# First layer's score-maximum items dealt behind single products of the shared experts, and unit matrix products into unused PSUM banks where TensorE waits

## What was changed

It does two things. First, in `experts` the loop over the shared experts is cut finer: one up product (4 instead of 8 matmuls) is followed by 3 items, one down product of a row tile (2 of the 8 into which the two runs are cut) by 2 items; 4*3 + 8*2 = 28 items are dealt there, as before. VectorE's additions of the shared result come two at a time, after every second row tile. Second, `keep_busy` issues n matmuls of the unit matrix with itself, spread to 512 columns (f16), into PSUM banks that hold nothing at that time, at fixed places of all four layers, some of them behind a wait that is new there.

```diff
-AHEAD = 7
+UP_ITEMS, DOWN_ITEMS = 3, 2
...
+def keep_busy(pe, m, place, n):
+    columns = place.shape[1]
+    moving = m.ident_h[:, :].unsqueeze(1).broadcast_to([P, columns // P, P])
+    for _ in range(n):
+        pe.matmul(place, m.ident_h[:, :], moving, start=True, stop=True, skip_group_check=True)
...
# attention_operands (first and fourth layer), tensor
                 routing.tensor_ranks(pe, 0)
+                pe.wait_ge(taken, 2 * NT)
+                keep_busy(pe, m, m.ps[:, 3, :], 7)
             if isinstance(routing, PairRouting):
                 pe.wait_ge(taken, 2 * NT)
                 routing.tensor_sums(pe)
...
                 if isinstance(routing, PairRouting):
                     routing.tensor_spread(pe, i)
+            if isinstance(routing, PairRouting):
+                pe.wait_ge(stored, NT - 1)
+                keep_busy(pe, m, m.ps[:, 4, :], 8)
+            if isinstance(routing, Routing):
+                keep_busy(pe, m, m.ps[:, 3, :], 7)
...
# operands_and_gated (second layer), tensor; BUSY_AT = 24
+                if n == BUSY_AT:
+                    pe.wait_ge(taken, 2 * NT)
+                    keep_busy(pe, m, m.ps[:, 0, :], 7)
                 up(n)
...
+            keep_busy(pe, m, m.ps[:, 0, :], 9)
             down(NQ - 1)
...
# experts (first layer)
-        ahead = 4 * AHEAD
+        ahead = 4 * UP_ITEMS + NT * DOWN_ITEMS
         rest = len(mp.items) - ahead
-        mp.share_out([(("shared", i), AHEAD, (4, 6)) for i in range(4)] +
+        mp.share_out([(("up", n), UP_ITEMS, (4, 6)) for n in range(2 * NC)] +
+                     [(("down", t), DOWN_ITEMS, (4, 6)) for t in range(NT)] +
                      [(("tiles", i, p), rest / (4 * pairs + 4), (4, 6)) for i in range(pairs + 1) for p in range(4)], 1)
...
-            up(0, 0)
-            up(0, 1)
-            mp.tensor_share(pe, ("shared", 0))
-            up(1, 0)
-            up(1, 1)
-            mp.tensor_share(pe, ("shared", 1))
-            down(0)
-            mp.tensor_share(pe, ("shared", 2))
-            down(1)
-            mp.tensor_share(pe, ("shared", 3))
+            for n in range(2 * NC):
+                up(*divmod(n, E_SH))
+                mp.tensor_share(pe, ("up", n))
+            for t in range(NT):
+                down(t)
+                mp.tensor_share(pe, ("down", t))
...
             mp.vector_start(dve)
-            mp.vector_share(dve, ("shared", 0))
-            mp.vector_share(dve, ("shared", 1))
-            add(0)
-            mp.vector_share(dve, ("shared", 2))
-            add(1)
-            mp.vector_share(dve, ("shared", 3))
+            for n in range(2 * NC):
+                mp.vector_share(dve, ("up", n))
+            for t in range(NT):
+                mp.vector_share(dve, ("down", t))
+                if t % 2 == 1:
+                    add(t - 1)
+                    add(t)
...
# mixing layer (third), tensor
+            if begun:
+                keep_busy(pe, m, m.ps[:, 4, :], 12)
             ffn_up(0)
...
             ffn_up(7)
+            pe.wait_ge(r_kept, NC * KD)
+            keep_busy(pe, m, m.ps[:, 4, :], 11)
             for t in range(NT):
                 out(t)
...
             ffn_up(8)
+            pe.wait_ge(third.stored, 1)
+            keep_busy(pe, m, m.ps[:, 4, :], 6)
             ffn_up(9)
             for t in range(NT):
                 mix_gate(t)
+            pe.wait_ge(gated, 5)
+            keep_busy(pe, m, m.ps[:, 4, :], 6)
             ffn_up(10)
...
             ffn_down(1)
+            if begin:
+                pe.wait_ge(coming.stored, NT // 2)
+                keep_busy(pe, m, m.ps[:, 4, :], 10)
...
# PairRouting.tensor_sums (fourth layer)
         pe.transpose(m.ps[0:2, 0, 0:P], f.red[:, 0:2], m.ident[:, :]).then_inc(self.maxes_turned, 1)
+        keep_busy(pe, m, m.ps[:, 3, :], 9)
         pe.wait_ge(self.ones_set, 1)
         pe.wait_ge(self.maxes_spread, 1)
         pe.matmul(m.ps[:, 1, 0:2], f.ones[0:2, :], f.diag[0:2, :], start=True, stop=True).then_inc(self.maxes_all, 1)
+        keep_busy(pe, m, m.ps[:, 3, :], 11)
         pe.wait_ge(self.sums, 1)
```

## The program it belongs to

```python
# attention: 16 heads of 16 channels, causal
scores = jnp.einsum('bhqd,bhkd->bhqk', q, k) / norm
scores = jnp.where(causal, scores, mask_value)
attn = jax.nn.softmax(scores, axis=-1)
out = jnp.einsum('bhqk,bhkd->bhqd', attn, v)
# feed-forward: 2 shared experts, and the best 2 of 16 routed ones
sh_mid = jax.nn.gelu(jnp.einsum('th,ehd->ted', xt, Wsh_up), approximate=False)
shared_out = jnp.einsum('ted,edh->th', sh_mid, Wsh_down)
probs = jax.nn.softmax(xt @ W_router, axis=-1)
top_v, top_i = jax.lax.top_k(probs, K_TOP)
rt_mid = jax.nn.gelu(jnp.einsum('th,ehd->ted', xt, Wrt_up), approximate=False)
routed_out = jnp.einsum('ted,edh->th', rt_mid * gate[:, :, None], Wrt_down)
```

## Baseline

| quantity | before |
|---|---|
| time, median of 3 runs (lowest to highest) | 4179.28 us (4177.04 to 4180.97) |
| the profiled execution's own time, and its span in the trace | 4183.61 us, 4181.9 us |
| mean granted TensorE clock, share of full speed | 0.934 |
| TensorE busy (matmuls) | 3558.0 us, 85% |
| VectorE busy | 2660.4 us, 64% |
| ScalarE busy | 1793.2 us, 43% |
| VectorE maxima of scores (line 760, first and fourth layer), 768 instructions | 697.2 us busy |

### Profiler output for the unedited kernel

How to read it: one execution, slowest core, us unless ns; L and a number is a source line. 1 busy time by engine, 2 the same in 40 slices (tenths; PEclk the granted TensorE clock), 3 DMA queues, 4 the chain that set the end, 5 groups by cost and what they waited for, 6 DMA issues and landing times. The chain is left out here.

```text
span 4181.9 us, 62076 instructions
## 1 busy us (share of the span) xinstructions
PE 3558.0 (85%) x23244; PEld 2158.6 (52%) x23244; DVE 2660.4 (64%) x5896; ACT 1793.2 (43%) x2806; POOL 812.9 (19%) x1018
## 2 busy tenths in 40 slices
PE   6887888778788889898867988987988988998898
PEld 3434335244474563736525666665744753663672
DVE  6767758578575674757656546545755765665765
ACT  2362552734745455464543443443045036126216
POOL 3012120121130110302102322321311311220220
PEclk8998989989899999999987999998998999999999
DMA  6413314124400000000010000002000000000000
GB/s 200 130 44 106 102 63 141 51 84 130 133 31 6 26 1 31 1 6 26 1 64 26 31 6 26 31 6 79 1 6 26 1 1 31 1 1 31 1 1 11
DMA packets 147083, 177.06 MB, mean 42 GB/s; under 512 B 16385, under 2 KB 123393, under 8 KB 146689
## 3 DMA queue, kind: packets, MB, share of 16 engines
q1 hardware_dynamic: 139008, 153.81, 11.6%
q0 software_dynamic: 6144, 16.79, 1.2%
q10 hardware_dynamic: 1632, 2.49, 0.2%
HBM read 126.40 MB, written 51.38 MB: 43 GB/s over the span
## 5 line engine op out<-in xcount | busy, mean ns | idle before, releaser
L760 DVE TENSOR_REDUCE arena<-ps 128x2 f32<-128x1024 f32 (+3 forms) x768 | 697.2, 952 | 109.8 <-PE ps L728 99.3
L952 ACT ACTIVATE arena<-ps 128x1024 f32<-128x1024 f32 (+3 forms) x768 | 572.9, 814 | 179.9 <-PE ps L867 176.1
L952 ACT ACTIVATE attention<-ps 128x1024 f32<-128x1024 f32 (+3 forms) x384 | 286.5, 811 | 211.3 <-PE ps L867 211.3
L884 PE MATMUL ps<-arena 128*17 128x512 f32 (+3 forms) x3072 | 337.1, 512 | 4.9 <-DVE arena L1036 4.9
L1036 DVE TENSOR_TENSOR arena<-arena,tri 128x256 f32<-128x256 f32 x512 | 209.1, 423 | 194.3 <-ACT arena L952 190.0
L2617 ACT ACTIVATE arena<-ps 128x256 f32<-128x256 f32 x192 | 63.6, 381 | 612.4 <-PE ps L2559 574.4
L867 PE MATMUL ps<-arena 64*128 64x512 f16 (+3 forms) x1536 | 246.7, 342 | 87.6 <-ACT arena L952 64.6
L884 PE MATMUL ps<-attention,live 128*33 128x512 f32 (+3 forms) x1536 | 289.3, 500 | 0.0
L867 PEld LDWEIGHTS ps<-arena 64*128 64x128 f16 x1536 | 70.7, 93 | 422.6 <-ACT arena L952 350.5
L728 PE MATMUL ps<-arena 64*128 64x512 f16 (+3 forms) x1536 | 234.1, 331 | 30.8 <-DVE arena L760 29.9
L1208 PE MATMUL ps<-gated_parts,weight_parts 128*128 128x256 f32 x1536 | 211.0, 291 | 46.2 <-DVE operands L1305 46.2
(11 more groups left out here) (333 smaller groups left out, 6985.6 us busy)
## 6 DMA issues: line engine op xcount, KB each, us to landing
arena<-w_experts SPq DMA_DIRECT2D x128, 256.0 KB, 3.4
acc<-sums SPq DMA_DIRECT2D x16, 1024.0 KB, 5.7
x_next<-sums SPq DMA_DIRECT2D x16, 1024.0 KB, 8.3
arena<-slots_x SPq DMA_DIRECT2D x32, 512.0 KB, 4.6
slots_y<-arena SPq DMA_DIRECT2D x32, 512.0 KB, 4.3
sums<-acc SPq DMA_DIRECT2D x24, 512.0 KB, 2.9
making<-basis SPq DMA_DIRECT2D x16, 768.0 KB, 6.7
slots_x<-arena SPq DMA_DIRECT2D x1, 4096.0 KB, 29.2
```

Source lines behind the costliest of these rows:

```text
L760: dve.reduce_max(a.mp[:, 2 * j:2 * j + 2, qt, c], out[:, :, 0:w], AX.X).then_inc(self.pair_out, 1)
L884: last = pe.matmul(m.ps[width * hh:width * hh + w, unit % 2, q0:CH], a.v[:, kt, vh, :], a.p[:, (pairs * n + hh // 2) % ring, hh % 2, q0:CH ...
L952: act.activation(a.p[:, v % ring, :, q0:CH], m.ps[:, b:b + 2, q0:CH], ACT.Exp, scale=HD ** -0.5).then_inc(exped, 1)
```

## Timing with the edit

The kernel now needs 1.6% less time.

| quantity | before | after |
|---|---|---|
| time, median (lowest to highest) | 4180.12 us (4177.04 to 4181.86) | 4116.35 us (4114.44 to 4120.02) |
| ratio, 95% interval | | 0.9843 (0.9831 to 0.9856) |
| span of the profiled execution | 4181.9 us | 4116.2 us |
| mean granted clock | 0.934 | 0.957 |

The kernel became 64 us faster. The forecast was 4114 us.

A forecast was written before the change was run, and what follows sets the result against it. The prediction took TensorE and VectorE to bound the first layer's shared experts in turn. Dealing, 40 us, plus unit products, about 25 us, made 65 us off the 4180.12 us kernel: 4114 us, 4076 to 4148 in 8 of 10 cases.

The forecast's parts named there:

- The forecast of the dealing: First layer's shared experts: cutting undivided products so two items cover each gives 10 us a batch, 40 us for four.
- The forecast of the unit products: Waits in all layers: each clock fall avoided gives 1 to 3 us, one or two a batch; about 25 us.
- The strongest way to end slower: Unit products outlast waits, delaying routing and normalisation; scatter or routed tiles absorb first layer's gain; about 4195 us; slower 0.03.

## Review

### Why the total came out right and its two terms did not

**The main cause.** Two thirds of the gain is TensorE's clock behind waits, which the unit products hold up; the rest is the finer dealing. With the unit products alone the kernel took 4124.84 us instead of 4178.39; with the dealing alone 4152.22; with both 4116.35 against 4180.12. When the unit products were cut from 512 columns to 16 in the changed kernel, with every wait and instruction kept, it took 4158.79 us: 42 of the 64 us were gone, and what was left is about what the dealing alone brings. The 24 products of the third layer that took 5.75 us behind full unit products took 8.51 us again, as before the change, and the mean granted clock of that layer's mixing fell from 0.98 back to 0.92. By stage the changed kernel gained 34.0 us in the first layer's experts (27.1 with the dealing alone), 20.1 in the third layer's mixing and 11.4 in the second layer's projection and gated products; gains and losses of up to 4.5 us in the other stages cancel.

**The forecast of the dealing, 40 us, was too high.** It said that VectorE idles some 15 us a batch during the shared experts' undivided products of 3.7 to 6.5 us, and that cutting these so that two items of score maxima cover each gives back 10 us a batch. The mechanism was right: from the first of these products to the first of the routed tiles, VectorE idled 18.3 of 44.9 us in the second batch, and with the dealing alone 8.7 of 36.5 us. That stretch gained 33.6 us over four batches, 8.4 each; a part of it is the clock, which was 0.94 there instead of 0.80. The step that failed was to end the account there. After the last item TensorE now waits 2.2 us for VectorE's last addition, and 2.1 us into the routed tiles the clock falls to 0.50 for 10.2 us: with the dealing alone the tiles took 332.8 us over four batches where they had taken 326.3. So the stage gained 27.1 us and the kernel 0.9941 (0.9924 to 0.9957), 18 to 32 us. Ten unit products in that wait brought the tiles of the changed kernel from 335.6 to 320.8 us. Two small figures were off as well: an up product at full clock, put at 1.85 us or less, measured 1.95 to 1.98, and a full-width item, put at about 1.1 us, measured 1.22.

**The forecast of the unit products, 25 us, was too low by half.** It took 1 to 3 us for each fall of the clock avoided and one or two falls a batch over twelve batches, which spans 12 to 72 us, and put the term in the lower part of that. It named two waits, of 3.6 and 3.9 us; the unit products fill two a batch in the second layer (3.1 and 3.7 us), four in the third (6.3, 3.9, 2.7 and 3.1) and three in the fourth (3.2, 3.7 and 2.4). With the unit products alone, the clock records of the traces show 23 falls fewer in the second layer's projection, the third layer's mixing and the fourth layer's operands and experts, about two a batch, and these stages took 44 us less, 1.9 us for each. So the size of a fall was right and their number was at the upper end. The first layer's experts, which the term did not count, gave another 9.4 us. In one batch of the third layer four runs of products became shorter: 8.51 to 5.75 us, 8.86 to 7.17, 2.58 to 2.11 and 9.22 to 7.17, 7 us in sum; the second layer gave about 3 us a batch. Alone, the unit products brought 0.9875 (0.985 to 0.990), 42 to 63 us.

**That 4114 us was so close to 4116.35 was luck.** The dealing was put 14 us too high and the unit products 29 us too low, and the forecast added the two, which together fall 16 us short of their sum.

**The strongest way to end slower came about only in small part.** It said that unit products outlast the waits and hold back the chains behind them. At most places the next product started no later: a wait of 3.94 us in the third layer is 3.94 us still, with 2.55 us of unit products in it. But the unit products ahead of a new block of the program held it up. From the last product before to the first behind it took 6.7 us instead of 6.3 between batches of the third layer, 3.3 instead of 2.4 ahead of the fourth layer's experts and 2.2 to 2.8 instead of 2.2 ahead of the first layer's, and within the fourth layer's routing 3.9 instead of 3.7. With unit products of 16 columns at the same places these times were as before the change. In sum the products start about 7 us later over the whole kernel.

**The parts do not add.** 26 us for the dealing alone and 54 us for the unit products alone make 80; together they gave 64 us. The first layer's experts nearly add (27.1 and 9.4 against 34.0). The difference is mostly in the fourth layer, whose instructions the dealing does not touch: 1338.4 us before, 1327.6 with the unit products alone, 1340.2 with both, 1328.7 when the wait behind the shared experts was filled as well. Without that layer's unit products the changed kernel was no slower (0.9825, 0.9809 to 0.9842, against 0.9843, 0.9831 to 0.9856). The unit products start the products behind them 1.0 us a batch later there, with either dealing. Where the clock falls in that layer differs between kernels with the same fourth layer; what decides it was not found. So 16 of the 30 us that the filled wait gained also stay unexplained.

### What to carry to other kernels

Where TensorE binds behind a wait, look at the granted clock of the products behind it, not only at the wait: here a few products of full width into a bank that nobody reads took a third off the next run (8.51 to 5.75 us) without shortening the wait at all. Not every stage answers to the clock: the first layer's operand stage took 186.6 to 190.3 us in all seven kernels, at mean clocks of 0.82 to 0.96 in its batches. Keep such products shorter than the wait, above all ahead of a new block. Deal small work behind the smallest whole product, so that the engine it feeds runs dry less (VectorE idled 6.8 us instead of 18.3). Then follow the seam that the new order makes, here a wait of 2.2 us that cost more in the tiles behind it than it lasted.

### What the runs showed of the hardware

In this kernel a fall of the clock cost less than half of the time at the lower level. In the third layer's mixing stage the clock went from 0.921 over 633.0 us to 0.976 over 612.8 us, 71 us less at 1.2 GHz; 20.1 us were gained. Part of the low-clock time was waiting: TensorE was busy in 70.9 of 100.5 us at the lower level before and in 19.2 of 29.2 us after, 52 us less, half of which is 26. The Trainium skill, "TensorE: Matmul & The Clock Gate", section Terms, puts the penalty at the throttled time times the share of the clock that is missing. By that rule the 71 us would be worth about 35 us, an estimate from that page; the 20.1 us measured are less.

The same 24 matmuls of the third layer took 8.51 us behind a wait of 6.3 us spent idle and 5.75 us behind one filled with unit products. The Trainium skill, "TensorE: Matmul & The Clock Gate", section "HAM oscillation — how this bites in real kernels", describes groups of products that each start cold after a wait. The traces agree: the mean clock was 0.65 over the 8.51 us and 1.00 over the 5.75 us.

The same instructions need not meet the same clock. In the kernel with the filled wait the fourth layer's operand stage took 53.18, 51.10, 49.41 and 52.75 us in its four batches, at mean clocks of 0.929, 0.967, 1.000 and 0.935. A gain of that size in a single profile of such a stage is not yet a gain of the change.
